# Second feed-forward of a fused eight-step block: maxima of the weighted hidden rows from squares in PSUM, two roundings and two multiplications moved

**Trace summary.** One profiled execution on the slowest core, in us unless ns is written; L12 is line 12 of the kernel. 1 busy time (PEld: TensorE's weight loads), 2 busy tenths in 40 slices (PEclk: granted clock), 3 DMA queues, 4 the chain that ended last, 5 costly groups with the idle time before them and its releaser, 6 DMA issues.

```text
span 703.9 us, 9911 instructions
## 1 busy us (share of the span) xinstructions
PE 607.5 (86%) x3313; PEld 440.0 (63%) x3313; DVE 503.8 (72%) x880; ACT 333.2 (47%) x524; POOL 296.9 (42%) x258
## 2 busy tenths in 40 slices
PE   5988988998789999999999999995798756599776
PEld 3556765554468888888888888873455422477453
DVE  6997767898575665657575656659789689954795
ACT  3763354777532433333343343332576438433683
POOL 4001323233434656656666656642234237410163
PEclk9998999999899999999999999997999879699996
DMA  8810003400206343333334333002000000000001
GB/s 285 296 71 30 1 1 129 198 1 1 91 0 202 112 145 125 134 127 104 127 122 148 118 127 104 30 1 89 1 1 2 0 2 0 1 1 0 1 15 46
DMA packets 26791, 52.62 MB, mean 75 GB/s; under 512 B 3218, under 2 KB 15588, under 8 KB 26372
## 3 DMA queue, kind: packets, MB, share of 16 engines
q1 hardware_dynamic: 26756, 52.17, 21.7%
HBM read 49.40 MB, written 2.76 MB: 74 GB/s over the span
## 4 chain that ended last, share of the span: by engine, by line
PE 51%; DVE 13%; ACT 6%; issue 2%; POOL 2%; DVEq 0%; ACTq 0%; POOLq 0%
PE ps L1955 25%; PE ps L1964 13%; PE ps L1859 2%; PE ps L2061 1%; PE ps L1721 1%; PE ps L2071 1%; DVE EX L1334 1%; DVE MX L1331 1%; ACT EX L932 1%; DVE T L1661 1%; PE ps L2090 1%; PE ps L2102 1%; PE ps L2139 1%; PE ps L2078 1%; POOL X L624 1%
## 5 line engine op out<-in xcount | busy, mean ns | idle before, releaser
L710 POOL TENSOR_TENSOR HE<-HE,CE 128x512 f32<-128x512 f32 x64 | 103.6, 1619 | 103.3 <-DVE HE L1447 96.8
L956 ACT ACTIVATE SGE<-ps 128x512 f32<-128x512 f32 x68 | 40.7, 598 | 159.0 <-PE ps L1955 159.0
L1447 DVE TENSOR_TENSOR HE<-SGE,ps 128x512 f32<-128x512 f32 x68 | 46.4, 682 | 86.4 <-ACT SGE L956 86.3
L1955 PE MATMUL ps<-LH,WH 128*128 128x512 f32 x272 | 84.4, 391 | 0.0
L1955 PE MATMUL ps<-LL,WH 128*128 128x512 f32 x272 | 84.1, 390 | 0.0
L1955 PE MATMUL ps<-LH,WL 128*128 128x512 f32 x272 | 83.7, 389 | 0.0
L1453 DVE TENSOR_TENSOR HLE<-HE,HHE 128x512 fp32r<-128x512 f32 x64 | 51.3, 801 | 15.3 <-ACT HHE L963 15.3
L1955 PEld LDWEIGHTS ps<-LL,WH 128*128 128x128 f32 x272 | 51.3, 189 | 10.8
L1955 PEld LDWEIGHTS ps<-LH,WH 128*128 128x128 f32 x272 | 51.3, 189 | 10.7
L1955 PEld LDWEIGHTS ps<-LH,WL 128*128 128x128 f32 x272 | 51.2, 188 | 10.7
L713 POOL TENSOR_TENSOR WL<-RAWE,WH 128x768 fp32r<-128x768 f32 x30 | 56.9, 1896 | 0.0
(11 more groups left out here) (317 smaller groups left out, 1299.8 us busy)
## 6 DMA issues: line engine op xcount, KB each, us to landing
CE<-comb SPq DMA_DIRECT2D x32, 512.0 KB, 3.9
RAWE<-in_moe SPq DMA_DIRECT2D x34, 384.0 KB, 4.3
W2F<-in_w SPq DMA_DIRECT2D x1, 3072.0 KB, 13.2
W2S<-in_w SPq DMA_DIRECT2D x8, 384.0 KB, 4.4
RAWGU<-in_wgu SPq DMA_DIRECT2D x1, 1408.0 KB, 6.4
X<-in_x SPq DMA_DIRECT2D x2, 512.0 KB, 4.0
CTXT<-in_ctxT SPq DMA_DIRECT2D x1, 1024.0 KB, 5.0
CTX<-in_ctx SPq DMA_DIRECT2D x1, 1024.0 KB, 8.2
```

The source lines that it names most:

```text
L710: nc.gpsimd.tensor_tensor(HE[:, g], HE[:, g], CE[:, slot, g * NB:(g + 1) * NB], ALU.mult).then_inc(ce_done, 1)
L956: nc.scalar.activation(SGE[:, q], ps[:, 2 * q, :], ACT.Silu).then_inc(silu_done, 1)
L1447: nc.vector.tensor_tensor(HE[:, q], SGE[:, q], ps[:, 2 * q + 1, :], ALU.mult).then_inc(up_done, 1)
L1955: last = nc.tensor.matmul(ps[:, 2 * q + m, :], w[:, slot, (2 * m + k) * P:(2 * m + k + 1) * P], x[:, k, g * NB:(g + 1) * NB], start=n == 0 ...
```

**Starting point.**

| what | value |
|---|---|
| measured, median of 3 | 705.27 us (703.14 to 706.47) |
| the profiled execution's own time | 705.7 us |
| its span | 703.9 us |
| PE busy over the span | 607.5 us (86%) |
| DVE busy over the span | 503.8 us (72%) |
| ACT busy over the span | 333.2 us (47%) |
| POOL busy over the span | 296.9 us (42%) |
| 572 to 594 us (first loop): PE, DVE, ACT, POOL busy | 17.18, 18.44, 17.40, 10.10 us, granted clock 0.89 |
| 594 to 602 us (end of the loop): the same | 3.05, 6.78, 4.96, 5.82 us, clock 0.71 |
| 602 to 608 us (first scales): the same | 0.53, 5.83, 0.39, 3.87 us, clock 0.50 |
| 608 to 619 us (down projection): the same | 11.00, 10.14, 5.98, 1.44 us, clock 0.86 |
| first transposes of the down part start | 607.47 us |
| transposes of batch 4 start | 615.33 us |

**Reference program.**

```python
def activation_quant(x):                       # per row
    s = 127 / jnp.clip(jnp.max(jnp.abs(x), axis=-1, keepdims=True), EPS, None)
    return jnp.clip(jnp.round(x * s), -128, 127) / s

def bit_linear(x, w):                          # w: ternary, one scale for the matrix
    return jnp.einsum('bsh,oh->bso', activation_quant(x), weight_quant(w))

def rms_norm(x, weight, eps=1e-6):
    return weight * (x * jax.lax.rsqrt(jnp.mean(x * x, axis=-1, keepdims=True) + eps))

h = silu(bit_linear(x, w_gate)) * bit_linear(x, w_up)
h = rms_norm(h, ln_weight)                     # ln_weight: 1024 values, not constant
return bit_linear(h, w_down)
```

**Change tried.**

- ScalarE squares each tile into PSUM (banks 4 and 5, or 6 and 7, by turns) instead of into SBUF, and squares ln_weight once. VectorE multiplies the squares by the squared ln_weight and takes the row's largest product in one instruction; GpSimd takes the root with a power of 0.5. The maximum of a batch follows one batch later in VectorE's order, not two.
- GpSimd still multiplies every tile by ln_weight, but no longer ahead of the maximum. The multiplications of batches 6 and 7 now wait until the first scales are made.
- ScalarE does the roundings of batches 0 and 1; VectorE keeps the other six.
- The banks of the down projection come in another order, with waits that guard banks 4 to 7, and some semaphores are merged.

```diff
-F2_DOWN = (6, 7, 2, 3)
+F2_DOWN = (2, 6, 7, 3)
...
+                pool.wait_ge(f2_amax, PAIRS * (h + 1))
+                nc.gpsimd.tensor_tensor(AMH[:, half], AMS[:, half], HALF[:, half], ALU.pow).then_inc(f2_rms, 1)
 
             for b in range(B):
                 if b == B - 2:
                     rms(0)
-
-                pool.wait_ge(f2_sq, b + 1)
+                    pool.wait_ge(f2_scaled, 1)
+                pool.wait_ge(f2_sq, b + 2)
                 nc.gpsimd.tensor_tensor(H2[:, b, :], H2[:, b, :], LNW[:], ALU.mult).then_inc(f2_weighted, 1)
             rms(1)
...
+            nc.scalar.activation(LNW2[:], LNW[:], ACT.Square).then_inc(f2_sq, 1)
...
+            def squares(b):
+
+                bank = 4 + 2 * (b % 2)
+                act.wait_ge(f2_h, 2 * (b + 1))
+                if b == 0:
+                    act.wait_ge(lnT_done, PAIRS * 6)
+                if b >= 2:
+                    act.wait_ge(f2_amax, b - 1)
+                nc.scalar.activation(ps[:, bank:bank + 2, :].rearrange("p a n -> p (a n)"), H2[:, b, :], ACT.Square,
+                                     accum_out=SSQ[:, b:b + 1]).then_inc(f2_sq, 1)
...
                 if b:
-                    act.wait_ge(f2_h, 2 * b)
-                    if b >= 2:
-                        act.wait_ge(f2_sq, b - 1)
-                    nc.scalar.activation(SQ[:], H2[:, b - 1, :], ACT.Square, accum_out=SSQ[:, b - 1:b]).then_inc(f2_sq, 1)
+                    squares(b - 1)
+            for b in range(2):
+                act.wait_ge(f2_scaled, 1)
+                act.wait_ge(f2_weighted, b + 1)
+                nc.scalar.activation(H2[:, b, :], H2[:, b, :], ACT.Copy, bias=MAGIC, scale=INVH[:, b:b + 1]).then_inc(f2_rounded[0], 1)
...
             def scale_h2(h):
 
                 half = slice(h * PAIRS, (h + 1) * PAIRS)
-                dve.wait_ge(f2_rms, h + 1)
-                dve.wait_ge(f2_amax, PAIRS * (h + 1))
+                dve.wait_ge(f2_rms, 2 * (h + 1))
...
-                link(nc.vector.tensor_tensor(INVH[:, half], INVH[:, half], RR[:, half], ALU.mult))
+                ins = nc.vector.tensor_tensor(INVH[:, half], INVH[:, half], RR[:, half], ALU.mult)
+                ins.then_inc(f2_scaled, 1)
+                dve.wait_ge(f2_scaled, h + 1)
...
             def round_h2(b):
-                nc.vector.tensor_scalar(H2[:, b, :], H2[:, b, :], INVH[:, b:b + 1], MAGIC, ALU.mult, ALU.add).then_inc(f2_rounded, 1)
+                dve.wait_ge(f2_weighted, b + 1)
+                nc.vector.tensor_scalar(H2[:, b, :], H2[:, b, :], INVH[:, b:b + 1], MAGIC, ALU.mult, ALU.add).then_inc(f2_rounded[1], 1)
 
             def amax_l2(b):
-                dve.wait_ge(f2_weighted, b + 1)
-                nc.vector.tensor_reduce(AMH[:, b:b + 1], H2[:, b, :], AX.X, ALU.max, apply_absolute_value=True).then_inc(f2_amax, 1)
+
+                bank = 4 + 2 * (b % 2)
+                dve.wait_ge(f2_sq, b + 2)
+                if b >= 2:
+                    dve.wait_ge(f2_amax, b - 1)
+                nc.vector.tensor_tensor_reduce(SQW[:, b % 2, :], ps[:, bank:bank + 2, :].rearrange("p a n -> p (a n)"), LNW2[:], 1.0, 0.0,
+                                               ALU.mult, ALU.max, AMS[:, b:b + 1]).then_inc(f2_amax, 1)
...
-                if b >= 2:
-                    amax_l2(b - 2)
+                if b >= 1:
+                    amax_l2(b - 1)
                 if b == PAIRS + 1:
                     mean_square(0)
             scale_h2(0)
-            round_h2(0)
-            round_h2(1)
-            amax_l2(B - 2)
+            amax_l2(B - 1)
             mean_square(1)
             round_h2(2)
             round_h2(3)
-            amax_l2(B - 1)
             scale_h2(1)
...
-                    pe.wait_ge(f2_rounded, b + 1)
-                    if b >= 2:
+                    if b < 2:
+                        pe.wait_ge(f2_rounded[0], b + 1)
+                    else:
+                        pe.wait_ge(f2_rounded[1], b - 1)
                         pe.wait_ge(f2_hT, b - 1)
+                    if b == 1:
+                        pe.wait_ge(f2_amax, B - 1)
+                    elif b == 2:
+                        pe.wait_ge(f2_amax, B)
...
                 for c in range(KC):
                     if g:
                         pe.wait_ge(k3_evac, c + 1)
+                    elif c:
+                        pe.wait_ge(x_new, 5 * B + 7)
```

More of the change, by code:

```diff
@@ L269, in build_program @@
         S2 = rf.put("S2", [P, 2, NB], F32)
-        SQ = rf.put("SQ", [P, HID2], F32)
+        SQW = rf.put("SQW", [P, 2, HID2], F32)
         HT2 = rf.put("HT2", [P, 2, HID2 // P, P], BF16)
+        LNW2 = rf.put("LNW2", [P, HID2], F32)
         rw = Region(wq_at)
@@ L279, in build_program @@
         rw = Region(arena_end // ALIGN * ALIGN - 20480)
+        assert rf.at <= rw.at
         KK = rw.put("KK", [P, KC, B, 2 * P], F32)
@@ L298, in build_program @@
         NMR = keep2("NMR", [P, B])
+        AMS = keep2("AMS", [P, B])
+        HALF = keep2("HALF", [P, B])
         GSC = keep2("GSC", [P, B])
@@ L320, in build_program @@
         gates_ready = sem("gates_ready")
-        decay_exp = sem("decay_exp")
         decay_ready = sem("decay_ready")
@@ L358, in build_program @@
         scales_ready = sem("scales_ready")
-        scales_stored = sem("scales_stored")
+        bounce_stored = sem("bounce_stored")
         scales_loaded = sem("scales_loaded")
@@ L402, in build_program @@
         f2_rms = sem("f2_rms")
-        f2_rounded = sem("f2_rounded")
+        f2_rounded = [sem("f2_rounded0"), sem("f2_rounded1")]
+        f2_scaled = sem("f2_scaled")
         f2_hT_psum = sem("f2_hT_psum")
@@ L445, in build_program @@
         combT_ready = sem("combT_ready")
-        comb_stored = sem("comb_stored")
         gu_psum = sem("gu_psum")
@@ L527, in _ @@
             sp.wait_ge(fold_stored, 2 * 16)
-            sp.dma_start(d["scales"], SWT[:]).then_inc(scales_stored, 16)
-            sp.wait_ge(scales_stored, 16)
+            sp.dma_start(d["scales"], SWT[:]).then_inc(bounce_stored, 16)
+            sp.wait_ge(bounce_stored, 16)
             flat = d["scales"].rearrange("t p -> (t p)")
@@ L551, in _ @@
             sp.wait_ge(combT_ready, 1)
-            sp.dma_start(d["comb"], COMBT[:]).then_inc(comb_stored, 16)
-            sp.wait_ge(comb_stored, 16)
+            sp.dma_start(d["comb"], COMBT[:]).then_inc(bounce_stored, 16)
+            sp.wait_ge(bounce_stored, 32)
             for r_ in range(4):
@@ L672, in _ @@
                 nc.gpsimd.tensor_scalar(row[:], row[:], TG[:, g:g + 1], None, ALU.mult).then_inc(rows_gated, 1)
+            nc.gpsimd.memset(HALF[:], 0.5).then_inc(consts_ready, 1)
             nc.gpsimd.memset(RUN[:], 1.0).then_inc(consts_ready, 1)
             nc.gpsimd.memset(RUNG[:], 1.0).then_inc(consts_ready, 1)
-            pool.wait_ge(consts_ready, 10)
+            pool.wait_ge(consts_ready, 11)
             nc.gpsimd.memset(RUN[:].rearrange("p (b e) -> p b e", b=B)[:, :, 0:1], 0.0).then_inc(consts_ready, 1)
@@ L772, in _ @@
             act.wait_ge(small_loaded, 7 * 16)
-            nc.scalar.activation(NW[:], TD[:], ACT.Exp).then_inc(decay_exp, 1)
+            nc.scalar.activation(NW[:], TD[:], ACT.Exp).then_inc(gates_ready, 1)
             nc.scalar.activation(TG[:], G[:], ACT.Tanh).then_inc(gates_ready, 1)
@@ L1194, in _ @@
             layer_norm(0)
-            dve.wait_ge(decay_exp, 1)
+            dve.wait_ge(gates_ready, 1)
             link(nc.vector.tensor_scalar(NW[:], NW[:], -1.0, None, ALU.mult))
@@ L1243, in update @@
                 moments(n + 1, b)
-            dve.wait_ge(gates_ready, 1)
+            dve.wait_ge(gates_ready, 2)
             for b in range(B):
@@ L1453, in expert_lo @@
                 nc.vector.tensor_tensor(HLE[:, q], HE[:, q], HHE[:, q].bitcast(F32), ALU.subtract).then_inc(lo_done, 1)
-            dve.wait_ge(consts_ready, 12)
+            dve.wait_ge(consts_ready, 13)
             router_scores()
@@ L1571, in mean_square @@
                 half = slice(h * PAIRS, (h + 1) * PAIRS)
-                dve.wait_ge(f2_sq, PAIRS * (h + 1))
+                dve.wait_ge(f2_sq, PAIRS * (h + 1) + 1)
                 nc.vector.tensor_scalar(SSQ[:, half], SSQ[:, half], 1.0 / HID2, RMS_EPS, ALU.mult, ALU.add).then_inc(f2_mean, 1)
```

**After the run.** About level: a run takes 0.37% less time than it did.

| what | before | after |
|---|---|---|
| median of 20 runs | 706.39 us | 703.18 us |
| ratio to before | 1 | 0.9963, 95% interval 0.9949 to 0.9978 |
| span of the profiled execution | 703.9 us | 701.7 us |
| T, start of the stage (first transposes of its normalized input) | 571.93 us | 573.91 us |
| T to the first product (start) | 5.93 | 5.73 |

The kernel became 2.6 us faster (0.37% of 706.39; the interval gives 1.6 to 3.6). The stage, cut at the same two transposes in both traces, is 2.72 us shorter. The two traces stand 1.98 us apart at the stage's start, so absolute times of the two can't be subtracted; every row of the table is a difference within one trace.

The account below looks back on a forecast made before the run. No engine was taken as full: a multiply, matmul and SiLU loop paces the first part, then TensorE idles until the first scales and rounding. -3.4 + 0.3 + 1.2 gives -1.9 us: 703.4 us, range 701.2 to 706.0.

Parts of the forecast that it names:

- no move beyond 0.5%: Whole kernel: time stays within 0.5% of before, chance 0.70; faster by more 0.19, slower 0.11.
- The main cause: First scales: two small VectorE operations, 1.58 and 2.28 us beside GpSimd's last multiplications, fall to about 0.2 us: 3.4 us off.
- The rounding on ScalarE: First tile's rounding after the first scales: about 1.05 us on ScalarE instead of 0.75 on VectorE, 0.3 us back.
- The loop's loss: Multiply, matmul and SiLU loop: maximum follows the same turn's square, 2.9 us per batch against 2.7, about 1.2 us over six.
- the forecast's round: Loop, square to next square: maximum 1.22, half a product 0.75, matmuls 1.2, SiLUs and square 2.6; given as 5.85 us.
- the stalled mean square: Loop: the stall of the mean square near 594 us was to stay.
- Behind the scales: After first scales: GpSimd's multiplications (4.64 us) and powers (about 2.3) precede second scales; batch 4 transposes near 613.4 us, not 615.33.
- the down part's own pace: Down part after the first scales: little more changes; the sum has no term for it.
- The way to a slower kernel: VectorE's loop turn: multiply-and-maximum takes two passes, 2.44 us, adding 1.2 us in seven batches, about 711 us; slower had 0.11.

**Why the prediction was right, and where it missed.**

The prediction was 703.4 us, 1.9 us less than the 705.27 before, with no move beyond 0.5% as the likeliest case. Measured were 703.18 us and 2.6 us less than before (0.9963, interval 0.9949 to 0.9978). That 703.18 lies so close to 703.4 is in part luck: the kernel before measured 706.39, 1.1 us above the three runs that the forecast started from, and the gain was larger than forecast.

**The main cause was named rightly.** Before, GpSimd's last two multiplications by the norm's weight (128x1024, 2.32 us each) ran just when VectorE made the first scales. Two VectorE operations on 128x4 values took 1.58 and 2.28 us, each ending within 0.1 us of the end of a multiplication, and from the last maximum to the finished inverse scales it took 4.29 us; after, 0.70 us. Predicted were 3.4 us off, measured 3.59. With GpSimd's hold alone taken out of the kernel after, that stretch was 3.9 us again and the kernel 1.8 us slower than before, 4.4 us slower than after. The Trainium skill, in "SBUF — State Buffer", section "Who interferes with whom", states that VectorE and GpSimd share a port pair under an exclusive lock, and that VectorE contends for it with operations that have two inputs in SBUF, and with `tensor_scalar` in its 2-port modes. The traces agree: the operations that were stretched are a two-input product (1.58 us) and `tensor_scalar` forms (2.28 us, and 2.80 for a rounding when the multiplications fell on it), while a maximum from SBUF took its usual time (1.22 us) beside a multiplication.

**The hold works only together with ScalarE's two roundings.** Held back alone, on the kernel before, the multiplications fell on the next small product (2.42 us instead of 0.30) and on VectorE's first rounding (2.80 instead of 0.77), and the kernel was 1.9 us slower (1.0027, 1.0004 to 1.0050). With both parts, and maxima taken from the weighted tiles as before, it was 2.9 us faster (0.9959, 0.9939 to 0.9978). The squares in PSUM add nothing that the times show, and in the traces the stage is shorter without them (47.91 us against 49.44 and 49.76). The prediction treated their cost rightly as a loss, but did not say that the gain needs none of them.

**The rounding on ScalarE was mis-sized as a cost of 0.3 us.** From the finished inverse scales to the first transposes it took 1.23 us instead of 1.16, a cost of 0.07. VectorE had to make another small product (0.33 us with its issue) ahead of its own rounding, and the sum left that out.

**The loop's loss was of the right kind; its total came close, its parts did not.** Forecast were 2.9 us per batch instead of 2.7, about 1.2 us over six batches. The four parts of the forecast's round add up to 5.77 us for two batches, not to the 5.85 written there, and two turns measured 5.73. But only four of the six turns grew. Measured from the first product of batch 0 to that of batch 6, at full clock, it is 18.36 us against 17.80: 0.56 us, half of the forecast. The turns alternate between 2.7 and 3.0 us, since the wait for the square bites in every other one, and the turn with the stalled mean square grew no longer (4.2 us in both). Another 0.4 us came behind the last product, where the last maximum waits for its square: 1.52 us against 1.12. Together this is 0.96 us against 1.2.

**Behind the scales GpSimd's late work held nothing.** The prediction had its two multiplications and two powers stand ahead of the second scales, and the transposes of batch 4 near 613.4 us, 1.9 us earlier, about where the first ones would have them anyway. Counted from the stage's start they came 2.73 us earlier (40.67 us against 43.40), and the rounding of that batch (612.95 to 613.6) was done 0.9 us before TensorE came to it (614.58).

**The step that missed is the clock.** The prediction held the down part's own pace for unchanged. Counted from the stage's start, its first transposes came 3.72 us earlier (31.82 against 35.54), but the way from there to the next part grew from 16.62 to 17.62 us. The clock came back to full 37.4 us into the stage, so that 5.5 us of the down part ran at half clock, and 3.5 us before; the first down projection's eight matmuls took 1.91 us instead of 1.06. Against this stood something that wasn't forecast either: in the trace of before, the last batch's matmuls ran at half clock (eight in 2.85 us), in that of after at full (1.89 us). In two kernels with the loop of before and the clock full to its end (the kernel before with the hold, with and without ScalarE's roundings), first to last product was 22.07 us against 23.04, so the half clock there cost 0.97 us, and the loop of after (22.64) is 0.57 us longer at the same clock. The 0.97 us can't be booked to the change: where the clock falls in the loop went with its level 17 to 13 us ahead of the stage, and two kernels that differ only in a wait reached 28.8 us into the stage fell on different sides (25.4 and 30.5 us).

**The sum** of the measured terms is -0.20 (start) - 0.97 (clock in the loop) + 0.57 (loop) + 0.40 (last maximum) - 3.59 (scales) + 0.07 (rounding) + 1.00 (down part) = -2.72 us for the stage, and the kernel moved by -2.6. In this pair of traces the two clock terms nearly cancel (-0.97 and +1.00). That was luck for a forecast without them, and the nearness of -2.72 to -2.6 confirms little: the start and the loop's clock differ between executions for reasons that lie ahead of the edits, while the -2.6 is a ratio over 20 executions. The terms that go with the change and have no clock in them add up to -2.55 us, against a forecast of -1.9; the scales, the rounding and the loop came out 0.19, 0.23 and 0.23 us better.

**The way to a slower kernel** named was a multiply-and-maximum in two passes, 2.44 us. It takes 1.22 us and a read of its accumulator of 0.08.

What stays open: what sets the clock's fall and rise, and how much of the down part's 1.00 us is the change's. That part took 16.6 to 16.9 us in four traces and 17.6 to 17.8 in four, and no run separates the kernel's share in this from the clock's state ahead of the stage. No run tried ScalarE's roundings, or the squares in PSUM, alone on the kernel before. The single effects of less than 1 us are read from traces; the times can't confirm them.

**What to carry to other kernels.**

Where tiny VectorE operations on the critical path take microseconds, look at what GpSimd runs beside them: here a 128x4 operation lasted until the 2.3 us multiplication ended. Moving GpSimd's work away helps only if what then runs beside it isn't VectorE work of the same kind on the path; give that to ScalarE, or to VectorE operations that were seen to run beside it untouched. When several parts change at once, try the cheap pair alone: here it held the whole gain, and the rewrite of the maxima none that the times show. And before a shift of the clock is called an effect of a change, compare its level ahead of the changed part: here it had parted already 17 us ahead of the stage.

**What the runs showed of the hardware.**

- A VectorE multiply with a running maximum, 128x1024 float32 from PSUM and SBUF, took 1.22 us, as much as a plain maximum, plus 0.08 us for its accumulator, and wasn't stretched by GpSimd's multiplication.
- Two VectorE operations on 128x4 values took 1.58 and 2.28 us beside GpSimd's multiplications of 128x1024 values, and 0.16 and 0.17 us without them; a rounding of 128x1024 values took 2.80 us instead of 0.77. ScalarE's roundings ran beside the same multiplications at 2.19 us for two.
- TensorE's clock was at half (1.2 GHz) or at full (2.4 GHz) 17 to 13 us ahead of the stage, four traces each; it fell 25.4 us into the stage in the first four and 30.5 to 31.0 us in the others, also for kernels that differ only in a wait reached later. The half clock made the loop 0.97 us longer.
